# Attention of each memory turn at tiles 11 to 30 instead of 9 to 28

**Profile.** One profiled execution on the slowest core, in us unless ns is written; L12 is line 12 of the kernel. 1 busy time (PEld: TensorE's weight loads), 2 busy tenths in 40 slices (PEclk: granted clock), 3 DMA queues, 4 the chain that ended last, 5 costly groups with the idle time before them and its releaser, 6 DMA issues. The chain is left out here.

```text
span 798.4 us, 14382 instructions; the slowest of 8 cores (790.9 to 798.4 us)
## 1 busy us (share of the span) xinstructions
PE 764.0 (96%) x4150; PEld 531.3 (67%) x4150; DVE 693.0 (87%) x2015; ACT 658.4 (82%) x1352; POOL 598.8 (75%) x692
## 2 busy tenths in 40 slices
PE   7988889999999999999999999999999999998978
PEld 5937556767676767666767666766666767676554
DVE  6886799999999999989999999999999998665564
ACT  6532689999999999989999999999999999994553
POOL 0542599888888888888888888888898888872700
PEclk9998899999999999999999999999999999999999
DMA  8300000020002000200020002000200000000000
GB/s 217 131 1 1 1 1 0 1 106 1 2 1 106 2 0 2 106 2 0 2 105 2 2 1 105 2 1 2 105 1 1 1 1 1 1 1 1 1 2 13
DMA packets 5079, 20.64 MB, mean 26 GB/s; under 512 B 2577, under 2 KB 3160, under 8 KB 3946
## 3 DMA queue, kind: packets, MB, share of 16 engines
q1 hardware_dynamic: 5002, 19.73, 7.3%
HBM read 19.46 MB, written 0.26 MB: 25 GB/s over the span
## 5 line engine op out<-in xcount | busy, mean ns | idle before, releaser
L972 POOL TENSOR_TENSOR k_wlow<-k_w,k_whigh 128x512 fp32r<-128x512 f32 x384 | 496.0, 1317 | 76.4 <-ACT k_whigh L1261 76.2
L1451 DVE SCALAR_TENSOR_TENSOR k_w<-bank,k_ew 128x512 f32<-128x512 f32 x512 | 345.9, 680 | 27.7 <-PE bank L1058 12.2
L1257 ACT ACTIVATE k_ew<-bank 128x512 f32<-128x512 f32 x512 | 302.9, 604 | 13.8 <-PE bank L1027 12.8
L1261 ACT ACTIVATE k_whigh<-k_w 128x512 fp32r<-128x512 f32 x384 | 244.6, 637 | 36.1 <-DVE k_w L1451 34.2
L1050 PE MATMUL bank<-k_whigh,k_thigh 128*128 128x512 f32 x384 | 215.8, 562 | 2.9 <-ACT k_kvs L1273 2.9
L1027 PE MATMUL bank<-k_pieces,k_sel 128*128 128x512 f16 x512 | 197.0, 386 | 3.9 <-DVE k_w L1451 3.6
L1058 PE MATMUL bank<-k_wlow,k_thigh 128*128 128x512 f32 x384 | 154.8, 403 | 0.0
L1055 PE MATMUL bank<-k_whigh,k_tlow 128*128 128x512 f32 x384 | 154.1, 401 | 0.0
L1053 PE MATMUL bank<-k_w,k_table 128*128 128x512 f32 x256 | 133.4, 603 | 0.0
L1027 PEld LDWEIGHTS bank<-k_pieces,k_sel 128*128 128x128 f16 x512 | 53.7, 105 | 85.3 <-issue 47.8
L1050 PEld LDWEIGHTS bank<-k_whigh,k_thigh 128*128 128x128 f32 x384 | 74.7, 195 | 25.3 <-issue 16.7
(11 more groups left out here) (302 smaller groups left out, 1103.0 us busy)
## 6 DMA issues: line engine op xcount, KB each, us to landing
k_table<-in_table SPq DMA_DIRECT2D x8, 2048.0 KB, 8.4
k_sel<-in_pair_sel SPq DMA_DIRECT2D x1, 512.0 KB
wtab<-in_w_tables SPq DMA_DIRECT2D x1, 288.0 KB, 3.0
bxcx<-in_ssm_bc SPq DMA_DIRECT2D x1, 256.0 KB, 4.1
wk<-in_wq_pk_keys SPq DMA_DIRECT2D x1, 256.0 KB, 6.4
e_w<-in_w SPq DMA_DIRECT2D x1, 256.0 KB
e_pick<-in_expert_pairs SPq DMA_DIRECT2D x1, 256.0 KB
out<-h SPq DMA_DIRECT2D x2, 128.0 KB, 2.0
```

The costliest lines, as they stand in the source:

```text
L972: G.tensor_tensor(wlow[:, r, :], wt[:, r, :], whigh[:, r, :].bitcast(F32), ALU.subtract).then_inc(s["wlow"], 1)
L1257: A.activation(ew[:, g % 4, :], Z[g % 4][:], ACT.Exp).then_inc(s["exp"], 1)
L1261: A.activation(whigh[:, g % RING, :], wt[:, g % RING, :], ACT.Copy).then_inc(s["whigh"], 1)
L1451: V.scalar_tensor_tensor(wt[:, g % RING, :], Z[g % 4][:], -SHIFT, ew[:, g % 4, :], ALU.is_ge, ALU.mult).then_inc(s["weight"], 1)
```

**Starting point.**

| what | value |
|---|---|
| time, median of 3 runs | 798.98 us (798.74 to 801.06) |
| the profiled execution's own time | 800.19 us |
| its span, slowest core (core 2) | 798.4 us |
| spans of the 8 cores | 790.9 to 798.4 us |
| granted clock of the cores | 0.975 to 0.991 |
| TensorE busy | 764.0 us (96%) |
| VectorE busy | 693.0 us (87%) |
| ScalarE busy | 658.4 us (82%) |
| GpSimd busy | 598.8 us (75%) |

**Computes.**

```python
q = (x @ Wq).reshape(b, n, HEADS, DIM) * DIM ** (-0.5)
kv_scores, indices = _pk(x, Wq_pk, pk_keys)          # top 16 of 64 x 64 keys, softmax
ind = indices + offsets[None, None, :, None]
k = jnp.einsum('bnhk,bnhkd->bnhd', kv_scores, keys_table[ind])
v = jnp.einsum('bnhk,bnhkd->bnhd', kv_scores, values_table[ind])
sim = jnp.einsum('bihd,bjhd->bhij', q, k)
sim = jnp.where(causal, sim, neg)
attn = jax.nn.softmax(sim, axis=-1)
out = jnp.einsum('bhij,bjhd->bhid', attn, v)
out = out.transpose(0, 2, 1, 3).reshape(b, n, HEADS * DIM)
return out @ Wo
```

**Patch.** Every tile number in `ATT` goes up by 2. Chunk `it` has its scores at tile 11 + 4 it instead of 9 + 4 it, its peak one tile later, its exponential three, its transpose four, its copy five, its product with the values six and its add seven tiles after the scores. The steps that lead to it stay where they are: query and row of inverses at tiles 4 and 5, `scale_keys` at 7, `value_project` at 8, `scale_values` at 9. The last turn's attention is not touched.

```diff
-    ATT = [dict(sim=9 + 4 * it, peak=10 + 4 * it, exp=12 + 4 * it, turn=13 + 4 * it, copy=14 + 4 * it, out=15 + 4 * it,
-                add=16 + 4 * it) for it in range(TT)]
+    ATT = [dict(sim=11 + 4 * it, peak=12 + 4 * it, exp=14 + 4 * it, turn=15 + 4 * it, copy=16 + 4 * it, out=17 + 4 * it,
+                add=18 + 4 * it) for it in range(TT)]
```

**Outcome.** Change in run time: +0.65%.

The changed kernel took 805.05 us (median of 4 runs, 803.66 to 805.45), the kernel before beside it 799.42 us (798.74 to 801.06): a ratio of 1.0065, 95% interval 1.0049 to 1.0082. That is 5.6 us slower.

A forecast was written before the change was run, and what follows sets the result against it. TensorE was taken to set the pace in a middle turn, with VectorE just as full. Own work zero, 0.1 us a turn gained against 0.2 us of added wait, net 0.1 us times 15: 799.0 + 1.5 = 800.5 us, range 793 to 808 us.

The forecast's parts named there:

- the forecast loss of 1.5 us: Net 0.1 us a turn of added waits over 15 turns, added to 799.0 us.
- the wait that the forecast named: Last transpose at tile 27 waiting for VectorE's add of tile 26: about 0.2 us a turn added.
- the first term: TensorE's own share of the moved work: full before and after, same instructions, so same cost, put at zero.
- The relief at tiles 10 to 14: VectorE relieved at tiles 10 and 14, where selections and a table part crowd: 0.1 us a turn gained.
- The added wait of the transposes for the adds: Tile 26's add comes behind a 1.41 us table subtraction, before behind 0.89 us halves: about 0.2 us a turn added.
- The strongest way to the other side: Relief at tiles 10 to 14 saves 0.4 us a turn, late transposes find operands ready: 793 us; faster by over 0.3%: 0.3.

**Why the prediction was right in its range and wrong in its mechanism.**

The prediction was 800.5 us with a range of 793 to 808 us and slower as the likeliest side, at 0.38. The time was 805.05 us against 799.42 us, 5.6 us slower, in the range and on that side; the forecast loss of 1.5 us was a quarter of it. That it fell in the range was luck as far as the working goes: the wait that the forecast named did not come, and the two costs that came were not in its sum.

In what follows, "the turns" are the 15 turns from the first to the last copy of a turn's table product, on a core without a lengthened turn: 594.4 us before, 600.1 us after.

**Main cause.** At the end of its chain the last chunk's product with the values moved to tile 29, beside the key scores and between the three passes of a split table product, and its add to tile 30. Moving just the copy, the product and the add of this one chunk in the kernel before gave 805.74 us, all of the loss. In the changed kernel it works in two ways of like size. First, VectorE, which works in order, stands still for 0.94 us a turn at that add; with the add one tile later it does not, the kernel took 802.68 us, and 2.8 of the 5.7 us in the turns came back. Second, the products with the values, of the second to the last chunk, cost TensorE more between the passes: with them issued behind the passes as well, the kernel took 799.11 us beside 798.94 us for the kernel before, and 3.7 us of the turns came back. That is more than the 2.9 us that were left; that the kernel before paid a little of this cost too would account for it, and no run shows that. Of the 2.9 us about half, 0.1 us a turn, is seen in the tiles of the moved products themselves; the other half is spread and not taken apart. The shares depend on what surrounds them: where only the last chunk's end was moved, its product cost 0.06 us a turn of 0.41, and the rest went with VectorE's wait of 0.58 us. That rest is told from the trace, for the add was not moved apart there.

**The step that failed: "its share of the work costs the same in the new place, and the first term is zero".** The prediction put TensorE's own share at nothing because TensorE is full before and after. It was full (5.00 of 5.00 us in every window shown), and its instructions were still not free to move. With the wait at the last add removed, the turns were still 2.9 us longer than before, 0.19 us each; putting products behind the passes took 0.25 us a turn away, 0.19 us of it as 0.06 to 0.07 us in each of tiles 21, 25 and 29. Before, the products with the values stood at every fourth tile, the one with the single full-precision product, and the last two parts of the last chunk's stood next to each other there (the four matmuls at 442.48 us above). That the neighbours change could have been read from the diff: a shift by two where the tiles repeat every four changes the neighbours of every operation.

**The relief at tiles 10 to 14, put at 0.1 us a turn.** The prediction took it from 2.1 us a turn that TensorE's weight loads wait for VectorE's weights, read over six turns of a core, one of them lengthened by a wait for a DMA. On cores without such a turn this wait, over twelve turns, was 1.7 us a turn before and 1.4 us after, so there was a relief, of 0.3 us. It gained nothing in the end, for TensorE then met another wait at tile 14, for the low weights of GpSimd, 0.65 us a turn on its weight loads where before there was none. Most of that came from VectorE being late: with only the last add moved by one tile it fell from 3.9 us over six turns to 0.4 us on one core and 2.4 us on another.

**The added wait of the transposes for the adds, put at 0.2 us a turn.** It was not there; the 2.9 us over six turns of such waits vanished. With the last add at tile 31 they were 3.1 us on the slowest core, as before the change. VectorE's table subtraction ahead of the add at tile 26 did no harm.

**What the sum missed.** It looked for TensorE waiting on VectorE at the transposes, and not for VectorE waiting on TensorE at the adds. The product itself takes 2.01 us from its first matmul to its end in both kernels. In the kernel before, VectorE came to the last add, at tile 28, 2.60 us after the product had begun, and a table subtraction of 1.16 us at tile 27 was on the way. After, at tile 30, it came 1.09 us after the product had begun, with only a table copy of 0.34 us on the way. With the add at tile 31 the next table subtraction and one more tile of weights stand ahead of it, and the wait is gone. The wait of 0.94 us cost about 0.25 us of each turn. Against the kernel with the add at 31, TensorE lost 0.11 us opening tile 8, where it waits for the scaled keys, and 0.50 us after tile 14 of the next turn, of which it had 0.31 us back by tile 19. The rest of the wait did not reach TensorE; that its pair scores run three tiles ahead is the likely reason and not shown.

**The strongest way to the other side**, 793 us by the early relief with late operands ready, did not come about. The best of the variants, with both parts of the loss repaired, came to the time of before and not below it.

**What to carry to other kernels.**

Where the engines run fixed lists against each other in a pattern of period four, shift by the period or check each operation's new neighbours: here two tiles put short matmuls between long passes, and took from ahead of an add on an in-order engine the work that had covered the product it waits for, so that it stood still for 0.94 us. Look for the wait in both directions, and look for its price later than its place: a VectorE wait at tile 30 was paid by TensorE at tiles 8 and 14 of the next turn (0.11 and 0.50 us), at tile 14 under another engine's name. A wait ascribed to an engine is worth an experiment before it is called the cause.

**What the hardware showed that was not expected.**

Taking work from GpSimd made the kernel slower: with six of its seven small additions of a turn left out, 804.54 us instead of 798.26 us. In the kernel before, VectorE's copy of a table part (128x384, float32) took 0.35 us beside GpSimd's short additions, and this copy elsewhere in the same turn 1.20 us, begun while one of its 1.3 us subtractions had 1.0 us to go; with the additions left out of the changed kernel the copy went from 0.35 to 0.99 us and the table's subtraction from 0.57 to 1.28 us. A copy that began 0.03 us ahead of a GpSimd subtraction took 0.34 us, and the subtraction 1.46 us instead of 1.28. In the traces of the kernels before and after (core 2 in both) 29 of the 56 such copies began while a GpSimd subtraction was under way, with 0.24 to 1.22 us of it to go; they took 0.46 to 1.43 us, and each ended 0.21 or 0.22 us after that subtraction did. So in these traces a copy's time went with how long the GpSimd instruction under way still ran, more than with how busy GpSimd was: its list was shorter by six additions where the copy took 0.99 us. No run isolates this from the rest of what leaving the additions out changed.

The 64-wide float32 products with the values cost more between passes of 512 than in a block: 0.06 to 0.07 us a tile in tiles 21, 25 and 29. In the one place compared here the extra time is seen at the pass. In the changed kernel's timeline each part of two such matmuls takes 0.19 to 0.21 us, and six in a block took 0.61 us, which is the same. But the pass at 446.61 us, behind such a part, has its successor 0.32 us later, where the pass at 444.89 us, behind key scores, had it 0.28 us later. No run here isolates what makes this difference of 0.04 us, and which part of the 0.06 us a tile it makes is open.

In each profiled execution some cores had a turn or two that were 1.1 to 1.6 us longer than on the other cores, not the same turn on each core. Core 2 of the kernel before had one, and in it VectorE waited once for the table's DMA:

```profile
DVE k_thigh L1364 <- DMA k_table<-in_table: 1.1, 1, 1.1
```

Where it falls on the slowest core, such a turn is worth about a quarter of this change in the metric; after the change the slowest core of the profiled execution had none. The sums over 15 turns were taken on cores without one.
